# One transposing transfer of a batch's split queries and keys becomes two, each with its own wait and semaphore

**Trace summary.** How to read it: one execution, slowest core, us unless ns; L and a number is a source line. 1 busy time by engine, 2 the same in 40 slices (tenths; PEclk the granted TensorE clock), 3 DMA queues, 4 the chain that set the end, 5 groups by cost and what they waited for, 6 DMA issues and landing times.

```text
span 615.4 us, 20001 instructions
## 1 busy us (share of the span) xinstructions
PE 536.7 (87%) x6463; PEld 375.4 (61%) x6464; DVE 476.3 (77%) x1478; ACT 458.3 (74%) x1127; POOL 387.7 (63%) x1100
## 2 busy tenths in 40 slices
PE   7457868998998989889999899899899989998986
PEld 2124546676666656666667667667666666666764
DVE  2645676787988999999778788888898999987431
ACT  1026557888988878888888788789888888887762
POOL 3344443556666777776666755566878898977450
PEclk8757878999999999999999999999999999999998
DMA  8846577777675537655656557655655446343200
GB/s 236 265 106 140 146 143 144 183 143 154 145 129 106 123 96 146 151 139 116 129 128 122 111 129 171 132 118 129 121 96 116 94 101 101 53 82 66 57 21 19
DMA packets 162555, 75.50 MB, mean 123 GB/s; under 512 B 138634, under 2 KB 160266, under 8 KB 162454
## 3 DMA queue, kind: packets, MB, share of 16 engines
q1 hardware_dynamic: 160630, 72.04, 55.3%
q10 hardware_dynamic: 1824, 2.19, 1.1%
HBM read 38.47 MB, written 1.40 MB: 65 GB/s over the span
## 4 chain that ended last, share of the span: by engine, by line
DVE 32%; DMA 19%; PE 19%; issue 14%; POOL 10%; ACT 4%; DVEq 1%; SPq 1%; ACTq 0%; POOLq 0%
DMA qkT<-stack 16%; DVE mx L1276 13%; PE bank L790 3%; PE bank L768 2%; PE bank L698 2%; PE bank L658 2%; POOL stack L1539 2%; DVE stack L1268 1%; PE bank L644 1%; DVE qy L1256 1%; DVE gated L1358 1%; PE bank L681 1%; DVE qss L1181 1%; PE bank L734 1%; POOL qy L1530 1%
## 5 line engine op out<-in xcount | busy, mean ns | idle before, releaser
L1276 DVE TENSOR_REDUCE mx<-bank 128x4 f32<-128x512 f32 x256 | 161.0, 680 | 21.9 <-PE bank L658 21.6
L932 ACT ACTIVATE e<-bank 128x512 f32<-128x512 f32 x256 | 136.7, 594 | 37.4 <-PE bank L681 36.2
L1539 POOL TENSOR_TENSOR stack<-rem,stack 128x144 bf16<-128x144 f32 x128 | 57.1, 457 | 54.6 <-ACT stack L918 54.6
L768 PE MATMUL bank<-h2A,wa 128*128 128x256 f32 x256 | 79.7, 400 | 1.5 <-ACT h2A L958 1.5
L790 PE MATMUL bank<-w,gT 128*128 128x144 f32 x512 | 78.2, 295 | 0.0
L698 PE MATMUL bank<-e,v 128*32 128x128 f32 x2048 | 71.0, 280 | 0.1
L644 PE MATMUL bank<-wa,hA 128*128 128x432 f32 x128 | 66.3, 602 | 3.7 <-ACT hB L876 1.7
L790 PEld LDWEIGHTS bank<-w,gT 128*128 128x128 f32 x512 | 68.6, 192 | 0.8
L658 PE MATMUL bank<-qkT 60*128 60x128 bf16 x1024 | 42.5, 224 | 25.9 <-DMA qkT<-stack 21.9
L681 PE MATMUL bank<-qkT 63*128 63x128 bf16 x1024 | 47.9, 219 | 17.5 <-DVE mx L1276 10.2
L681 PEld LDWEIGHTS bank<-qkT 63*128 63x128 bf16 x1024 | 31.6, 94 | 49.1 <-issue 42.5
(11 more groups left out here) (150 smaller groups left out, 1348.1 us busy)
## 6 DMA issues: line engine op xcount, KB each, us to landing
mod<-mod_scratch SPq DMA_DIRECT2D x60, 432.0 KB, 3.8
wa<-in_wcat SPq DMA_DIRECT2D x4, 576.0 KB, 5.2
qkT<-mT SPq DMA_DIRECT2D x128, 6.0 KB
ws_raw<-in_wlast SPq DMA_DIRECT2D x4, 445.5 KB
mod<-in_wcat SPq DMA_DIRECT2D x4, 432.0 KB, 6.5
mod<-mod_scratch ACTq DMA_DIRECT2D x4, 432.0 KB, 5.6
w<-in_w2cat SPq DMA_DIRECT2D x4, 360.0 KB, 5.9
out_x<-x SPq DMA_DIRECT2D x8, 144.0 KB, 1.9
```

The lines of the kernel that those rows point to most:

```text
L768: pe.matmul(dst, wa[:, w, cols], h2A[:, par, :], start=True, stop=False)
L932: act.activation(e[:, par, g * GRP:(g + 1) * GRP, :], bank[K_BANK[par][g]][:], ACT.Exp, scale=float(D) ** -0.5).then_inc(e_rdy[g], 1)
L1276: dve.tensor_reduce(mx[:, par, g * GRP:(g + 1) * GRP], bank[S_BANK[par][g]][:].rearrange("p (h k) -> p h k", k=T), AX_X, ALU.max).then_inc ...
L1539: pool.tensor_tensor(slots[:, of, k, 0:D], heads(rem[:, par, :])[:, of, :], slots[:, of, 3, 0:D], ALU.subtract).then_inc((x3q_rdy, x3k_rdy ...
```

**Old kernel.**

| | before |
|---|---|
| time, median of 3 runs | 618.0 us (614.7 to 618.6) |
| profiled execution: its time, its span | 617.15 us, 615.4 us |
| busy: PE, DVE, ACT, POOL | 87%, 77%, 74%, 63% |
| chain that ended last | DVE 32%, DMA 19%, PE 19%, issue 14%, POOL 10%, ACT 4% |
| of it, DMA qkT<-stack | 16% |
| transposing transfers | 64, median 4.5 us to landing |
| PE and its weight loads idle until DMA qkT<-stack | 53.2 us, 47 times |

**Computes.**

```python
mod = silu(c) @ w_ada + b_ada                      # six vectors per batch: shift, scale, gate, twice
h = norm(x) * (1 + sc_msa) + sh_msa
qkv = (h @ w_qkv + b_qkv).reshape(B, N, 3, 16, 9)
q, k, v = qkv[:, :, 0], qkv[:, :, 1], qkv[:, :, 2] # layers 1 and 3 normalise q and k per head
attn = softmax(einsum('bqhd,bkhd->bhqk', q, k) * 9 ** -0.5)
o = einsum('bhqk,bkhd->bqhd', attn, v).reshape(B, N, 144) @ w_proj + b_proj
x = x + g_msa * o
h = norm(x) * (1 + sc_mlp) + sh_mlp
x = x + g_mlp * (gelu(h @ w1 + b1) @ w2 + b2)      # 576 hidden channels
```

**Change tried.** Two transfers in place of one.

Each batch's transfer is issued as two, queries (`k` 0) and keys (`k` 1), 128 x 1024 bfloat16 each, one after the other on the same queue. Both come after the waits for `slots1` and `x2_rdy`. The first waits for the queries' third part, the second for the keys'. Each has semaphores of its own; `query_scores` and `first_part` wait for both.

```diff
-        qkT_in = [sem(f"qkT_in{i}") for i in range(2)]
+        qkT_in = [[sem(f"{n}T_in{i}") for i in range(2)] for n in "qk"]
...
                 sp.wait_ge(slots1, b + 1)
                 sp.wait_ge(x2_rdy, b + 1)
-                sp.wait_ge(x3q_rdy, b + 1)
-                sp.wait_ge(x3k_rdy, b + 1)
                 ge(sp, st_pe[1], b + 1 - QT_BUFS)
-                sp.dma_start(qkT[:, b % QT_BUFS].rearrange("p k i t -> p (k i) t"),
-                             stack[:, par].rearrange("p h w -> p (h w)"), transpose=True).then_inc(qkT_in[par], 16)
+                for k in range(2):
+                    sp.wait_ge((x3q_rdy, x3k_rdy)[k], b + 1)
+                    sp.dma_start(qkT[:, b % QT_BUFS, k], stack[:, par, H * k:H * (k + 1)].rearrange("p h w -> p (h w)"),
+                                 transpose=True).then_inc(qkT_in[k][par], 16)
...
                 par, u = b % 2, b % QT_BUFS
-                pe.wait_ge(qkT_in[par], 16 * (b // 2 + 1))
+                for k in range(2):
+                    pe.wait_ge(qkT_in[k][par], 16 * (b // 2 + 1))
                 (s01_after, s23_after)[h](b)
...
-                ge(act, qkT_in[par], 16 * (b // 2))
+                for k in range(2):
+                    ge(act, qkT_in[k][par], 16 * (b // 2))
                 act.copy(stack[:, par, :, 0:D], heads(src)).then_inc(x1_rdy, 1)
```

**Forecast.** The prediction took the kernel, where the change acts, as bound by a loop through GpSimd, VectorE, the 512 KB transfer, TensorE and the maxima. Its sum: 618.0 - 3.4 + 1.7 = 616.3 us, range 608 to 628.

**After the run.** New time over old: 1.009, so slower.

The changed kernel takes 623.5 us (median of four executions, 616.8 to 625.4) against 616.35 us for the kernel before (four executions, 614.5 to 618.6). The ratio is 1.009, with a 95% interval of 1.0047 to 1.0134: slower by about 0.9%. Ratios and intervals leave out executions more than 1.5% above the fastest of the same kernel; medians do not.

The account below looks back on a forecast made before the run.

Parts of the forecast that it names:

- the queries' head start: Where GpSimd's third parts end last, the query transfer goes about 0.42 us earlier; about eight such batches, 3.4 us won.
- a slightly later landing: Data movement outlasts issue, so the pair lands as the whole did or 0.1 us later; 17 transfers, 1.7 us lost.
- the eight batches of the chain where GpSimd ends last: Chain transfers waiting for GpSimd's two third parts, 0.83 us a pair; the query transfer can go 0.42 us earlier.
- the nine others: Chain transfers where VectorE's copy of the slots ends last; both new transfers wait for it, so no head start.
- The 17 transfers on the chain of waits: Of 64 transposing transfers, about 17 at 5.2 to 5.6 us make the chain's 98 us, 16% of the span.
- Queue time was taken as idle: On SyncE's queue: busier with two transfers, but said to have idle time; no loss was put in the sum.
- The rival: Large fixed issue cost or data gap: each transfer lands 0.6 us later, about 630 us; slower by over 1%: 0.29.

Follow-up runs that it names:

- two comparisons: The changed kernel timed twice, unaltered, against the kernel before: 623.5 us, ratio 1.009, then 621.65 us, ratio 1.0096.
- the slower trace of the change: Trace from the second timing of the unaltered changed kernel (621.65 us, ratio 1.0096 to the kernel before); its span is 621.9 us, the first trace's 615.0.

**Why the forecast of no change was wrong.**

**What was forecast.** 616.3 us in a range of 608 to 628, from 618.0 us before: 3.4 us won by the queries' head start (their transfer is issued when their own third part is done, before the keys' part), 1.7 us lost by a slightly later landing. The measured time lies in the range and within 1%, but on the other side, and clear of its scatter: 0.9% slower, two comparisons agreeing (1.0090 and 1.0096).

**The main cause.** Two things make up the 5.5 to 6 us, in about equal parts. First, each transposing transfer has a fixed price on its queue. A half took 1.32 us where the whole took 1.97, so the pair holds the queue 0.67 us longer, and this uses up the head start. With this alone, that is with both halves on one semaphore, or with the two waits in the other order, the kernel took 1.0047 and 1.0030 of the time before, 2 to 3 us. How these divide between the later landing and the longer held queue was not shown; with one semaphore the pairs landed no later on average over all batches, and the kernel still took 2.9 us more. Second, TensorE waited for the keys first and for the queries behind them, so that a wait already met stood between the landing and the scores: 0.09 us in place of 0.05 us. Turning the order of the waits, and nothing else, gave a ratio of 1.0030 where the change had 1.0096. That both play a part is shown; their sizes are known only roughly, as the intervals just overlap and one more, idle wait in the kernel before moved it by 0.3% for no known reason. The Trainium skill ("Perfetto Trace Analysis", section "Identifying Dependency Chains") says that an instruction that waits on several engines may get EventSemaphore instructions, with the further conditions, ahead of it. The trace agrees: it shows 1,049 of them on TensorE in place of 980.

**The steps that failed, in the forecast's own terms.** The queries' head start was to bring the pair 0.32 us forward, net, in the eight batches of the chain where GpSimd ends last; over all such batches the pair landed 0.06 us later on average (5.26 against 5.20 us). That is 8 x 0.38 = 3.0 us, the largest error in the sum. The pair was to land 0.1 us later in the nine others; it was 0.23 us, 9 x 0.13 = 1.2 us. With both put right the sum is 2.5 us lost in place of 1.7 won, an estimate, and the kernels with one semaphore or with the waits turned lost 2 to 3. What is left of the slowdown is a term that the sum put at nothing: the second wait. The 17 transfers on the chain of waits were counted rightly, 8 of them behind GpSimd, though they took 5.0 to 8.9 us each and not 5.2 to 5.6.

**The landing.** The forecast took a half at 1.0 to 1.3 us of queue time and concluded that the pair lands as the whole did, or 0.1 us later, because moving the data takes longer than the issue. In one batch with little else on the DMA engines the halves cost 1.26 and 1.33 us, the second just past the edge of that range, and the DMA engines ran low between them: their share dipped from 1.16 to 0.77. That pair landed 4.44 us after its issue against 4.31, close to the 0.1 us. Over all batches where VectorE ends last it was 0.38 us later at the median and 0.23 on average. With four transfers in place of two the step shows in large: a quarter costs 1.27 us of queue, nearly as much as a half, the last one lands 2.1 us later than a second half, and the kernel takes 702.2 us.

**The head start.** 3.4 us were forecast for it (0.42 us in eight batches). The mechanism is there: where GpSimd ends last, the fastest quarter of the pairs landed within 4.26 us, against 4.46 for the whole. But the queries' issue, at 1.31 us, lasts longer than the head start of 0.42 to 0.6 us, so the keys' issue begins later than the whole's did. In the slower batches this loses more than is won, and the mean is 5.26 against 5.20 us. With the head start taken away the pair landed at 5.54 us, and the kernel took 1.0104 of the time before against 1.0096, 0.9 us more, which cannot be told from nothing.

**Queue time was taken as idle.** The forecast said that SyncE's queue is busier but has idle time. It has, but the maxima's transfer comes soon behind: in one batch ScalarE's copy for it was done about 0.75 us after the whole transfer's issue had ended, and the second half takes 0.67 of that. One transfer as before with a 16-byte transfer behind it, which held the queue 0.73 us and moved no landing of queries or keys, cost 1.0034 (1.0004 to 1.0063); one of 0.93 us cost 1.0066.

**The second wait was not in the sum at all.** It was a line of the diff and seemed free. One more wait, for something long met, cost nothing: put into the kernel before it gave 0.997, a gain that is not explained. Behind the wait for what lands last it is not free. The trace shows 29 starts x 0.04 = 1.2 us for it directly. The time says more: the ten executions with the keys waited for first average 621.9 us, the 22 with one semaphore or turned waits 618.8, a difference of 3.1 us with a standard error of about 1.1 (2.6 us with the two longest executions of those kernels counted in). Part of the rest may be TensorE's clock. The mean granted clock was 0.9505 in the ten, 0.9537 in the others and 0.9555 in the kernel before, and between executions of one and the same kernel 0.001 less went with about 0.3 us more time (all executions but those with four transfers). By that, 0.003 is worth about 1 us, an estimate. Whether the lower clock follows from the waits or is scatter, no run shows.

**The rival.** The strongest other side named in the forecast was a large fixed cost of the second transfer or a gap in the data, 0.6 us for each transfer and 630 us in all. Its mechanism was the right one for about half of the loss; its size was 0.2 to 0.4 us where VectorE ends last, and 0.06 us on average where GpSimd does.

**What to carry to other kernels.**

Before a transfer is split for a head start, compare the head start with the queue time of one part: here 0.42 to 0.6 us against 1.31 us, and the second part then started later than the whole did. Count the other transfers on the same queue as well. Where an engine waits for two things, let the wait for the one that comes last be the last before the instruction, and look in the trace for starts at 0.05 or 0.09 us behind the landing. In this kernel that meant writing it first: of two waits in the source, the one written last stood first in the program.

**What the runs showed of the hardware.**

The transposing transfer between two on-chip buffers held the SyncE queue for 1.97 us at 512 KB, 1.32 at 256 KB and 1.27 at 128 KB (medians; the shortest was 1.19): below 256 KB the size hardly counts. Its shortest ways to landing were 4.3, 3.1 and 2.4 us. From the step of 1.2 us between 512 and 256 KB, about 1.9 us of each does not shrink with size, an estimate. The Trainium skill ("DMA: Bandwidth & Descriptors", section "Anatomy of one DMA — SWDGE (gpsimd) path") gives a fixed part of about 2.0 us for transfers that GpSimd issues. The estimate for these, which SyncE issued, comes out close to that.

A plain transfer of 16 bytes took 0.26 us on the queue ahead of a transposing one and 0.73 us right behind it.

In the kernel with four transfers, where TensorE stood idle for longer before the scores, the mean granted clock was 0.86 in one stretch of 100 us, that is partly at 1.2 GHz. The kernel before held 2.4 GHz from 103 us on for 500 us. In the slower trace of the change the clock fell to 1.2 GHz from 317.3 to 324.1 us.
